# Gated cross-attention with ternary feed-forward: normalisation of x on ScalarE, token sums from f16 halves

### Which function is being tuned?

```python
x = x + tanh(g_xattn[0]) * attention(LN(x), ctx)      # softmax(q k^T / sqrt(32)) v, then w_o
x = x + tanh(g_ffn[0])   * feed_forward(LN(x))

def feed_forward(x):
    h = x @ absmean(W_fc).T            # absmean(W): each weight becomes -1, 0 or 1
    h = gelu(h)
    h = LN(h) * ln_w + ln_b            # over the 2048 hidden values of each token
    return h @ absmean(W_proj).T
```

### What does the change do?

In attention, the two passes that write `xn` go from VectorE to ScalarE, as `x * rs + shift`. VectorE also writes minus the mean, and GpSimd multiplies it by `rs` to give `shift`. ScalarE does the passes at the end of its pair. In feed-forward, `s12` is split into two f16 halves, scaled by 4 and 1/128: two passes of ScalarE and two of VectorE at the end of each group. `token_sums` multiplies both halves by f16 ones, in 16 f16 matmuls instead of 8 f32 ones, and stands after block 14 of `down` instead of block 12.

```diff
+AHEAD = 3
+S_SCALE = (2.0 ** 2, 2.0 ** -7)
...
-        def norm_x(i):
+        def norm_x(i, for_act=False):
...
+            if for_act:
+                nc.vector.tensor_scalar(less_mean[:], mv[:, :, 0], -1.0, None, ALU.mult)
             nc.vector.tensor_scalar(ve[:], mv[:, :, 1], LN_EPS, X_SCALE ** -2, ALU.add, ALU.mult).then_inc(ve_ready, 1)
...
+        def scale_x_on_act(i):
+
+            nc.scalar.wait_ge(shift_ready, i - AHEAD + 1)
+            nc.scalar.wait_ge(xt_prod, 2 * i)
+            for s in range(2):
+                nc.scalar.activation(xn[:, s, :], xs[:, ds(i, 1), s, :].rearrange("p a n -> p (a n)"), ACT.Identity,
+                                     bias=shift[:, s:s + 1], scale=rs[:, s:s + 1]).then_inc(xn_ready, 1)
...
                         def rstd(i):
                             pool.wait_ge(ve_ready, i + 1)
+                            pool.wait_ge(xn_ready, 2 * i)
                             g.tensor_tensor(rs[:], ve[:], neg_half[:, 0:2], ALU.pow).then_inc(rs_ready, 1)
+                            pool.wait_ge(rs_ready, i + 1)
+                            g.tensor_tensor(shift[:], less_mean[:], rs[:], ALU.mult).then_inc(shift_ready, 1)
...
                             o_high(i, 1)
                             if sums and not i:
                                 abs_sum(i, 1)
+                            if norm_ahead:
+                                scale_x_on_act(i + AHEAD)
...
                             if norm_ahead:
                                 dve.wait_ge(x_in, 16 * i + 32)
-                                norm_x(i + 3)
+                                if not first:
+                                    dve.wait_ge(shift_ready, i)
+                                norm_x(i + AHEAD, for_act=True)
...
                             norm_o(i, 1)
-                            if norm_ahead:
-                                scale_x(i + 3)
-                            elif x_ahead:
+                            if not norm_ahead and x_ahead:
                                 weight_pieces()
...
+            s12_half = t1[:, 2:4, :].bitcast(f16).rearrange("p a (k n) -> p a k n", k=2)
...
                     def token_sums(g, first):
-                        pe.wait_ge(s1_done, HB * g + HB)
-                        pe.wait_ge(s2_done, HB * g + HB)
+                        pe.wait_ge(sums_lo, 2 * g + 2)
...
                         for k in range(2):
                             for tt in range(GT):
-                                last = mm(SB[:, k * GT + tt:k * GT + tt + 1], s12[:, k, tt * P:(tt + 1) * P], ones[:, 0:1],
-                                          start=True, stop=True)
+                                for a in range(2):
+                                    last = mm(SB[:, k * GT + tt:k * GT + tt + 1], s12_half[:, a, k, tt * P:(tt + 1) * P], ones_h[:],
+                                              start=(a == 0), stop=(a == 1))
...
-                            if n == 12:
+                            if n == 14:
                                 token_sums(g, first)
...
+                    def sum_high(g, k, first):
+
+                        act.wait_ge((s1_done, s2_done)[k], HB * g + HB)
+                        if k == 0 and not first:
+                            act.wait_ge(st_prod, g)
+                        a_.mul(s12_half[:, 0, k, :], s12[:, k, :], S_SCALE[k]).then_inc(sums_hi, 1)
...
+                    def sum_low(g, k):
+                        dve.wait_ge(sums_hi, 2 * g + k + 1)
+                        v.scalar_tensor_tensor(s12_half[:, 1, k, :], s12[:, k, :], S_SCALE[k], s12_half[:, 0, k, :],
+                                               ALU.mult, ALU.subtract).then_inc(sums_lo, 1)
+
                     def moments(g):
 
+                        sum_low(g, 0)
+                        sum_low(g, 1)
                         dve.wait_ge(st_prod, g + 1)
```

More of the change, by code:

```diff
@@ L98, in build @@
         rs = sb(keep, "rs", [P, 2])
+        less_mean = sb(keep, "less_mean", [P, 2])
+        shift = sb(keep, "shift", [P, 2])
         NT = 2 * NP
@@ L107, in build @@
         g_rs = sb(keep, "g_rs", [P, GT])
-        aseq, ve_ready, rs_ready, xn_ready = (sem("a_" + n) for n in ("ln_seq", "ve_ready", "rs_ready", "xn_ready"))
+        aseq, ve_ready, rs_ready, xn_ready, shift_ready = (sem("a_" + n) for n in (
+            "ln_seq", "ve_ready", "rs_ready", "xn_ready", "shift_ready"))
         s_x1 = sem("x1_loaded")
@@ L156, in build @@
         neg_half = sb(keep, "neg_half", [P, 8])
+        ones_h = sb(keep, "ones_h", [P, 1], f16)
         att = ExitStack()
@@ L298, in _ @@
                         g.memset(neg_half[:], -0.5)
+                        g.memset(ones_h[:], 1.0)
                         g.memset(vs[:], 0.0).then_inc(vs_zero, 1)
@@ L784, in abs_sum, with one_pair @@
                                          accum_out=asum[:, 2 * i + k:2 * i + k + 1]).then_inc(abs_done, 1)
-                        def one_pair(i, q_ahead=True, x_ahead=True, sums=False):
+                        def one_pair(i, q_ahead=True, x_ahead=True, sums=False, norm_ahead=True):
                             exp(i, 0)
@@ L816, in _ @@
                             one_pair(i, sums=True)
-                        with act.Fori(PW, NP - 2) as i:
+                        with act.Fori(PW, NP - 3) as i:
                             one_pair(i)
-                        one_pair(NP - 2, x_ahead=False)
-                        one_pair(NP - 1, q_ahead=False, x_ahead=False)
+                        one_pair(NP - 3, norm_ahead=False)
+                        one_pair(NP - 2, x_ahead=False, norm_ahead=False)
+                        one_pair(NP - 1, q_ahead=False, x_ahead=False, norm_ahead=False)
                     @block.vector
@@ L935, in one_pair @@
                             norm_o(i, 1)
-                            if norm_ahead:
-                                scale_x(i + 3)
-                            elif x_ahead:
+                            if not norm_ahead and x_ahead:
                                 weight_pieces()
-                            elif q_ahead:
+                            elif not norm_ahead and q_ahead:
                                 scale_group(0, (0, 1))
@@ L996, in build @@
              z_prod, gelu_done, sq_done, s1_done, s2_done, gw_hi, gw_ready, r_prod, st_prod, sseq, ge_ready, grs_ready,
-             r_read, fin, ob_ready, sums_out, x_biased, xh_ready, xl_ready) = (sem("f_" + n) for n in (
+             r_read, fin, ob_ready, sums_hi, sums_lo, sums_out, x_biased, xh_ready, xl_ready) = (sem("f_" + n) for n in (
                 "pick_made", "column_sums", "column_sums_out", "column_sums_bcast", "consts_done",
@@ L1000, in build @@
                 "sq_done", "s1_done", "s2_done", "gw_hi", "gw_ready", "r_product", "stats_product", "stats_seq", "ge_ready",
-                "grs_ready", "r_read", "final_seq", "ob_ready", "sums_out", "x_biased", "x_hi", "x_lo"))
+                "grs_ready", "r_read", "final_seq", "ob_ready", "sums_hi", "sums_lo", "sums_out", "x_biased", "x_hi", "x_lo"))
             x_turned = [sem("f_x_turned0"), sem("f_x_turned1")]
@@ L1187, in group @@
                                 x_high(g + 1, (h - 9) // 2, first)
+                        sum_high(g, 0, first)
+                        sum_high(g, 1, first)
                     group(0, 0, first=True)
@@ L1219, in add_square @@
                             v.tensor_tensor(s12[:, 1], s12[:, 1], sq[:, h % 4], ALU.add).then_inc(s2_done, 1)
+                    def sum_low(g, k):
+                        dve.wait_ge(sums_hi, 2 * g + k + 1)
+                        v.scalar_tensor_tensor(s12_half[:, 1, k, :], s12[:, k, :], S_SCALE[k], s12_half[:, 0, k, :],
+                                               ALU.mult, ALU.subtract).then_inc(sums_lo, 1)
                     def moments(g):
+                        sum_low(g, 0)
+                        sum_low(g, 1)
                         dve.wait_ge(st_prod, g + 1)
-                        v.tensor_scalar(negm[:], SB[:, 0:GT], -1.0 / HF, None, ALU.mult).then_inc(sseq, 1)
+                        v.tensor_scalar(negm[:], SB[:, 0:GT], -1.0 / (HF * S_SCALE[0]), None, ALU.mult).then_inc(sseq, 1)
                         dve.wait_ge(sseq, 2 * g + 1)
@@ L1227, in moments @@
                         dve.wait_ge(sseq, 2 * g + 2)
-                        v.scalar_tensor_tensor(ge[:], SB[:, GT:2 * GT], 1.0 / HF, m2[:], ALU.mult, ALU.subtract).then_inc(sums_out, 1)
+                        v.scalar_tensor_tensor(ge[:], SB[:, GT:2 * GT], 1.0 / (HF * S_SCALE[1]), m2[:], ALU.mult, ALU.subtract).then_inc(sums_out, 1)
                         dve.wait_ge(sums_out, g + 1)
```

### What does the profiler show before the change?

How to read it: one execution, slowest core, us unless ns; L and a number is a source line. 1 busy time by engine, 2 the same in 40 slices (tenths; PEclk the granted TensorE clock), 3 DMA queues, 4 the chain that set the end, 5 groups by cost and what they waited for, 6 DMA issues and landing times.

```text
span 843.2 us, 15432 instructions
## 1 busy us (share of the span) xinstructions
PE 810.8 (96%) x5760; PEld 489.8 (58%) x5760; DVE 700.3 (83%) x1178; ACT 414.2 (49%) x675; POOL 232.6 (28%) x184
## 2 busy tenths in 40 slices
PE   4889999999999999989999999999999999999997
PEld 4577777777777777754454454444544544545443
DVE  6799999999999999886968959969779599576765
ACT  1466564444444444345537546555376365453651
POOL 2320006988888810010300303003003021201100
PEclk9999999999999999999999999999999999999999
DMA  8056451111111000000120210300302103012011
GB/s 289 1 201 226 151 174 51 51 50 50 50 50 50 25 0 1 1 2 0 22 30 1 69 32 19 82 1 25 75 1 59 41 1 90 9 37 62 1 38 62
DMA packets 47015, 45.92 MB, mean 54 GB/s; under 512 B 32128, under 2 KB 32640, under 8 KB 46976
## 3 DMA queue, kind: packets, MB, share of 16 engines
q1 hardware_dynamic: 46976, 45.43, 17.4%
HBM read 29.69 MB, written 8.39 MB: 45 GB/s over the span
## 4 chain that ended last, share of the span: by engine, by line
issue 48%; POOL 6%; DVE 0%; POOLq 0%
POOL xs L1062 6%; DVE t L1234 0%; POOL grs L1071 0%; POOLq L1012 0%; DVE t L1258 0%; POOLq L1062 0%; POOL g_rs L1055 0%; POOL t L1050 0%; POOLq L1073 0%; POOL t L1045 0%; POOLq L1060 0%; DVE gr L1238 0%; POOLq L1070 0%; POOL t L1048 0%; POOLq L562 0%
## 5 line engine op out<-in xcount | busy, mean ns | idle before, releaser
L1098 PE MATMUL R<-wt,gw 128*128 128x512 f16 x1024 | 236.7, 379 | 0.0
L1168 ACT ACTIVATE gf<-Z 128x512 f32<-128x512 f32 x128 | 75.7, 592 | 200.4 <-PE Z L1087 200.4
L1098 PEld LDWEIGHTS R<-wt,gw 128*128 128x128 f16 x1024 | 100.1, 98 | 119.5 <-issue 0.8
L1203 DVE SCALAR_TENSOR_TENSOR gw<-gf,wsc,gw 128x512 f16<-128x512 f32 x128 | 101.5, 793 | 59.2 <-ACT gw L1174 59.2
L1087 PE MATMUL Z<-g_xt,wt 128*128 128x512 f16 x512 | 117.9, 379 | 1.1 <-PEq L562 1.1
L1087 PE MATMUL Z<-g_xt_odd,wt 128*128 128x512 f16 x512 | 117.7, 379 | 0.0
L681 PE MATMUL psum<-wo,ot 128*128 128x512 f16 x384 | 88.2, 379 | 6.6 <-DVE ot L852 6.6
L1174 ACT ACTIVATE gw<-gf,wsc 128x512 f16<-128x512 f32 x128 | 92.4, 722 | 4.4
L196 PE MATMUL psum<-xt,wq 128*128 128x256 f16 x768 | 91.4, 273 | 1.2 <-DVE pr L952 1.1
L1087 PEld LDWEIGHTS Z<-g_xt,wt 128*128 128x128 f16 x512 | 50.0, 98 | 61.9 <-issue 2.0
L1087 PEld LDWEIGHTS Z<-g_xt_odd,wt 128*128 128x128 f16 x512 | 50.1, 98 | 60.4
(11 more groups left out here) (139 smaller groups left out, 1109.4 us busy)
## 6 DMA issues: line engine op xcount, KB each, us to landing
xs<-x SPq DMA_DIRECT2D x16, 512.0 KB, 5.6
wt<-w_ffn SPq DMA_DIRECT2D x8, 1024.0 KB, 5.3
wc<-w_ffn SPq DMA_DIRECT2D x16, 512.0 KB, 3.3
out<-ob SPq DMA_DIRECT2D x28, 256.0 KB, 2.1
wt<-wk_t SPq DMA_DIRECT2D x1, 1024.0 KB, 7.6
wt<-wq_t SPq DMA_DIRECT2D x1, 1024.0 KB, 9.8
wt<-wv_t SPq DMA_DIRECT2D x1, 1024.0 KB, 12.8
wt<-wo_t SPq DMA_DIRECT2D x1, 1024.0 KB, 13.9
```

Source lines behind the costliest of these rows:

```text
L1098: last = mm(R[tt][:, :], gw[:, a, h, tt * P:(tt + 1) * P], wpr[:, h, :], start=(h == 0 and a == 0), stop=(h == HB - 1 and a == 1))
L1168: a_.activation(gf[:, h % GR], Z[h % NZ][:, :], ACT.Gelu, scale=1.0 / X_SCALE).then_inc(gelu_done, 1)
L1203: v.scalar_tensor_tensor(gw[:, 1, h, :], gf[:, h % GR], wsc[:, h:h + 1], gw[:, 0, h, :], ALU.mult, ALU.subtract).then_inc(gw_ready, 1)
```

### How fast was the old version?

| what | value |
|---|---|
| time, median of 3 | 844.1 us |
| the profiled execution's own time | 844.9 us |
| its span | 843.2 us |
| TensorE (PE) busy | 810.8 us, 96% |
| VectorE (DVE) busy | 700.3 us, 83% |
| ScalarE (ACT) busy | 414.2 us, 49% |
| GpSimd (POOL) busy | 232.6 us, 28% |
| granted TensorE clock | 0.994 of full speed |

### Did it help?

The edit saved 1.6% of the run time.

The changed kernel took 830.59 us (median of four runs, 829.97 to 830.98), the kernel before in the same session 843.93 us (843.09 to 844.2). The ratio is 0.9843, with a 95% interval of 0.9826 to 0.986: faster by 13.3 us.

What follows compares the result with a forecast made beforehand. TensorE, busy for 96% of the span, was taken as the bound, so only its idle time and own work could be saved: 844.1 - 6.6 - 8.0 + 3.6 = 833.1 us; predicted 833.2 us, range 829.5 to 837.5.

Steps and rivals of the forecast that it cites:

- token sums: Feed-forward: 16 f16 matmuls at 0.04 us, about 0.7 us, replace passes holding TensorE 1.71 us; minus 8.0 us over 8 groups.
- Attention: Before a pair's projection: with scaling on ScalarE, o_low comes about 1.1 us earlier and TensorE's wait vanishes, minus 6.6 us.
- No stall for the halves: Feed-forward group end: halves ready near 719.3, TensorE asks near 721.3; the slower case was 2.3 us waiting per group.
- Between groups: Feed-forward: the later moments hide behind the next group's first six blocks, so nothing is lost there.
- The end: Last feed-forward group: nothing hides the chain from sums to last store, which starts two blocks later, plus 3.6 us.
- GpSimd's extra product: Attention: GpSimd's added product of two columns fits into its idle time.

### Why was the prediction right?

The kernel was forecast 10.9 us faster (833.2 us, range 829.5 to 837.5) and became 13.3 us faster, 830.59 us. The direction and the cause behind each of the three terms were right; the mis-sized term is that of the token sums.

The main causes of the measured gain are two. In feed-forward, the 16 passes of the token sums hold TensorE for 0.41 us instead of 1.71 us: 8 groups x 1.30 = 10.4 us, of which 3.45 us are given back at the end. The period of a group fell from 56.95 to 55.65 us, by the same 1.30 us. With this half of the change alone the kernel took 837.07 us beside 844.23 us. In attention, TensorE's wait ahead of the second output projection of a pair is gone in six pairs, because VectorE makes the low half that this projection needs without first spending 2.65 us on scaling x; with that half alone it took 837.99 us beside 844.23 us.

**Attention, forecast -6.6 us.** Measured -6.2 us. The forecast read the whole idle time of the row as removed. One wait of 1.4 us of it, that of the last pair, stays, and six of 0.87 us go, 5.2 us. But the period of such a pair shrank from 21.17 to 20.12 us, by 1.05 us: the idle time is counted from the end of the scores just before, and without the wait the projection starts 0.17 us ahead of that end (266.74 against 265.16 + 1.75). Six times 1.05 is 6.3 us. So two errors nearly cancel, and that 6.6 came near 6.3 is in part luck.

The prediction named the two scaling passes of VectorE, 2.65 us long while GpSimd compares weights, as what holds up the low half. That is the cause, but it did not ask why they were 2.65 us when the same passes took 0.99 us in other pairs. Nor were they long wherever GpSimd compares: of the eight pairs with comparisons the first took 0.99 us, the second 1.71 us and six 2.64 to 2.67 us, and those six are the pairs in which TensorE waited. They were stretched by GpSimd's comparisons, and the stretch makes the six waits: with GpSimd's comparisons cut to 16 of 1024 columns, which leaves nearly all feed-forward weights zero, and VectorE's program as before, the passes took 0.54 us each and the kernel 838.07 us beside 843.49 us. Nor did it take ScalarE: with the passes left on VectorE but behind the low half the kernel took 838.05 us beside 844.23 us, and with one useless GpSimd instruction of 0.72 us, which only moves the comparisons later, 837.93 us beside 843.49 us. In all four ways (passes on ScalarE, short comparisons, the later place, later comparisons) the six waits are gone. The medians gained 6.2, 5.4, 6.2 and 5.6 us over the kernel before in the same session, which do not differ clear of the noise; in the traces the stretch from the projection at 61 to 62 us to the last one shrank from 311.2 us by 6.4, 6.3, 6.0 and 6.4 us. The Trainium skill says in "SBUF — State Buffer", section "Who interferes with whom", that VectorE and GpSimd share one pair of ports under an exclusive lock and that a `tensor_scalar` like this scaling can contend for it in a mode that uses both pairs. That the two disturb each other agrees with the 2.65 us here and with GpSimd's own 3.01 us instead of 2.85 us in the second of the two comparisons that the scaling overlaps; which mode VectorE was in no run shows.

**Token sums, forecast -8.0 us, measured -10.4 us.** This is the step that was off: "about 0.7 us" for 16 f16 passes, priced at 0.04 us each from passes of 66 columns. With one column they came at 0.41/16 = 0.026 us each, while the f32 ones came at 1.71/16 = 0.107 us. The row that the price was taken from has 66 columns, and it was too dear for passes of one. A weight load took 96 ns in f16 and 192 ns in f32 by the records, and the records of neighbours overlap, so the spacing and not the duration is the price. The Trainium skill, "TensorE: Matmul & The Clock Gate", section "Weight-path perf modes — Fast Weight Load (FWL) and DoubleRow", says that loads of 128 weights are sped up for types other than f32; the spacings, four to one, agree with a dearer f32 load, though no run here separates the load from the rest of the pass.

**No stall for the halves.** The forecast had the two f16 halves of the sums ready about 2 us before TensorE asks for them. Right: they were ready at 704.76 and asked for at 706.91. The two blocks by which the sums moved are more than the halves need. Between groups nothing was lost either, as forecast: the period of a group fell by the full 1.30 us.

**The end, forecast +3.6 us**, because the chain from the last group's sums to the last store starts two blocks later. Right: with the sums of the last group alone moved back by two blocks the kernel took 827.36 us, against 830.59 us, and by the trace two blocks are 3.45 us. From the sums to the end it is 10 us in every kernel of the study, bound by VectorE.

**GpSimd's extra product** was to fit into its idle time. Right: that idle time ahead of the power was 2.77 us in a pair and is 1.62 us now.

**The sum.** With the measured terms, 843.93 - 6.3 - 10.4 + 3.45 = 830.7 us, and 830.59 us was measured.

### What carries over to other kernels?

When one line has two durations in the same trace, ask which neighbour makes the long one before moving the work to another engine. Here a shift of GpSimd by 0.7 us, or a swap of two VectorE steps, was worth about as much as a new ScalarE path with its extra mean and product. And where one iteration order serves all groups, look at the last one by itself: work deferred to hide something inside the loop has nothing to hide behind at the end, and cost 3.2 to 3.5 us here that one condition gave back.

### What did the runs show of the hardware?

The stretch of VectorE's two f32 scaling passes hangs on where in a comparison of GpSimd, of about 2.85 us, they run. The starts are those of the first scaling pass after the start of the comparison; then follow the duration of both passes together and of each (they overlap by 0.08 to 0.09 us):

| kernel | comparison starts | scaling starts | into it | both passes | each |
|---|---|---|---|---|---|
| GpSimd later, first such pair | 142.93 | 143.29 | 0.36 | 1.49 | 1.03, 0.54 |
| scaling behind the low half, first such pair | 145.73 | 146.50 | 0.77 | 1.08 | 0.63, 0.54 |
| GpSimd later, steady | 263.08 | 264.05 | 0.97 | 1.00 | 0.54, 0.54 |
| scaling behind the low half | 246.09 | 247.12 | 1.03 | 0.99 | 0.54, 0.54 |
| before, first such pair | 143.33 | 144.37 | 1.04 | 0.99 | 0.54, 0.54 |
| before, second pair | 162.86 | 164.50 | 1.64 | 1.71 | 0.54, 1.25 |
| before, steady | 267.69 | 269.43 | 1.74 | 2.65 | 1.40, 1.33 |

Both passes of the second pair of the kernel before, and the second pass of a steady pair, in which GpSimd's second comparison starts at 249.35:

```profile
164.50 1.71 DVE L130 TENSOR_SCALAR xn<-xs,mv,rs 128x512 f32 x2
...
249.58 1.33 DVE L130 TENSOR_SCALAR xn<-xs,mv,rs 128x512 f32 x1
```

With no GpSimd work beside them, both passes take 0.99 us. The passes that ran at full pace lie inside one comparison: they start 0.95 us or more after its start and end at most 2.18 us after it. A pass that starts earlier, or that would reach further into the comparison's end, is stretched, both together by up to 1.66 us in this table. The 2.65 us span two comparisons: the first of the passes runs from 1.74 us into one past its end, and the second starts about 0.2 us into the next. The Trainium skill ("SBUF — State Buffer", section "Who interferes with whom") says that whoever issues first keeps the shared ports for the whole instruction and the other is fully blocked. The rows at 0.97 to 1.04 us differ: two passes ran at full pace inside a comparison that had begun before. Here the measurement decides. The starts and ends of GpSimd's instructions are rough in this profile, so the true phase may be shifted against these numbers; what makes the middle of a comparison free was not tried and stays open.
